# Second half of the preceding tokens multiplied unscaled, constants on ScalarE's queue, last 16 down blocks in dead features' place

### What does this kernel compute?

```
xn = x * rsqrt(mean(x*x) + eps) * rms_w
f = sigmoid(xn Wf + bf);  z = (xn Wz) * sigmoid(xn Wzg);  h_t = f_t h_(t-1) + z_t
y = (silu(xn Wga) * (xn Wgb) * h) Wout + b + x
x1 = layernorm(x + y)
H = silu(x1 Wg) * (x1 Wu);   out = layernorm(x1 + H Wd)
```

### What was edited?

The first two products, of the first and the second half by the same weight, run slice by slice beside the second half's sums of squares. All second-half products take `rw`, which is x times rms_w in bf16 without the root, made by VectorE (even slices) and ScalarE (odd slices) from `xs[1]` as it lands; ScalarE copies the row of 1/root to `rrow`, and VectorE multiplies each such product by it (`scale`). `xnorm` of the second half stays, for the steps. The list of direct products alternates the halves. The five constants are issued on ScalarE's queue ahead of its work; the own tokens' loads wait for eight products. Some `xnorm` and `xsum` of the own tokens move to other steps, the first weight sums ahead of step 0. The last 16 down blocks are loaded during group (1, 1) into `wl`, the place of `hh[0]`, have 128 taken off in group (1, 2), and the last group runs j outside. The layer norm's root reads the variance with eps as its bias, and the last tile is normalised by ScalarE (768 columns) and VectorE (1280).

The core of the diff (declarations of tiles and semaphores are left out in part):

```
@@ -30,10 +30,11 @@
-DIRECT = ((0, 0, PF), (0, 0, PZG), (0, 0, PZ), (0, 1, PF), (0, 1, PZG), (0, 1, PZ), (1, 0, PF), (1, 1, PF),
+DIRECT = ((0, 0, PF), (0, 1, PF), (0, 0, PZG), (0, 1, PZG), (0, 0, PZ), (0, 1, PZ), (1, 0, PF), (1, 1, PF),
@@ -217,6 +219,8 @@
+    rw = [at("rw0", [128, 8, 512], BF16, 88), at("rw1", [128, 8, 512], BF16, 170)]
+    rrow = at("rrow", [128, 512], F32, 178)
@@ -236,6 +240,7 @@
+    scaled = [tA[0], tB[0], tA[1], tB[1]]
@@ -243,6 +248,7 @@
+    wl = [at(f"wl{b}", [128, 2048], BF16, 4 * b) for b in range(16)]
@@ -251,6 +257,7 @@
+    epv = at("epv", [128, 1], F32, M + 1.8125)
@@ -339,13 +353,12 @@
                 for c in range(8):
+                    if n == 2 and c == 0:
+                        sy.wait_ge(s_mm, 8)
...
                                  in_=d_xf[n // 2][n % 2, :, 2 * c:2 * c + 2, :]).then_inc(s_xs[n % 2][c], 16)
-                if n == 0:
-                    for dst, src in ((rmv, d_rms), (fbv, d_fb), (gscv, d_gsc), (uscv, d_usc), (idb, d_idb)):
-                        sy.dma_start(out=dst[:], in_=src).then_inc(s_c, 16)
@@ -371,6 +384,12 @@
             for tt in range(NTT):
+                if tt == NTT - 1:
+                    sy.wait_ge(s_nm, 2 * tt + 1)
+                    sy.dma_start(out=d_out[tt * 128:(tt + 1) * 128, 0:LAST], in_=yb[:, 3, 0:LAST]).then_inc(s_st, 16)
+                    sy.wait_ge(s_nv, 1)
+                    sy.dma_start(out=d_out[tt * 128:(tt + 1) * 128, LAST:D], in_=yb[:, 3, LAST:D]).then_inc(s_st, 16)
+                    break
@@ -381,7 +400,8 @@
-            g.wait_ge(s_xs[0][4], 16)
+            g.memset(epv[:], EPS).then_inc(s_id, 1)
+            g.wait_ge(s_xs[0][3], 16)
@@ -433,8 +453,7 @@
-            for n in range(128):
-                tc, dg, b = n // 64, n // 16 % 4, n % 16
+            for n in range(112):
@@ -447,8 +466,10 @@
-                dst = wd[n % NDN]
-                g.dma_start(out=dst, in_=d_dn[dg, b].rearrange("p a c -> p (a c)")).then_inc(s_wd[n % NDN], 16)
+                g.dma_start(out=wd[n % NDN], in_=d_dn[n // 16 % 4, n % 16].rearrange("p a c -> p (a c)")).then_inc(s_wd[n % NDN], 16)
+                if 80 <= n < 96:
+                    g.wait_ge(s_mm, MM_DN + dn(0, 3, 3) + 1)
+                    g.dma_start(out=wl[n - 80][:], in_=d_dn[3, n - 80].rearrange("p a c -> p (a c)")).then_inc(s_wl, 16)
@@ -473,6 +494,18 @@
+            def direct_k(g, k):
...
+                b, h, m = DIRECT[g]
+                w = DIRECT_W.index((b, m))
+                if h:
+                    x = rw[k // 8][:, k % 8, :]
+                else:
+                    x = xq[0][B11 if k < 8 else B21][:, k % 8, :]
+                ins = t.matmul(psA[:, g % NB, :], wb[w % 4][:, k, :], x, start=(k == 0), stop=(k == 15))
+                if k == 15:
+                    ins.then_inc(s_mm, 1)
@@ -484,21 +517,26 @@
                 for k in range(16):
-                    if g in (0, 3):
-                        t.wait_ge(s_xn, 16 * h + k + 1)
-                    x = xq[0][(B11, B12)[h] if k < 8 else (B21, B22)[h]]
-                    ins = t.matmul(psA[:, g % NB, :], wb[w % 4][:, k, :], x[:, k % 8, :], start=(k == 0), stop=(k == 15))
-                ins.then_inc(s_mm, 1)
+                    direct_k(g, k)
...
             spread(0)
-            direct(0)
+
+            t.wait_ge(s_w[0], 16)
             for c in range(8):
+                for k in (2 * c, 2 * c + 1):
+                    t.wait_ge(s_xn, k + 1)
+                    direct_k(0, k)
+                t.wait_ge(s_rw, c + 1)
+                t.wait_ge(s_ra, c + 1)
+                for k in (2 * c, 2 * c + 1):
+                    direct_k(1, k)
                 stat(1, c)
+            direct(2)
             spread(1)
-            for g in range(1, ND):
+            for g in range(3, ND):
@@ -521,14 +559,14 @@
                 t.wait_ge(s_cb, 5 * q + 4)
-                t.wait_ge(s_xc, 16 if q < Q_OWN else 40)
+                t.wait_ge(s_xc, 20 if q < Q_OWN else 40)
...
                 t.wait_ge(s_cb, 5 * q + 5)
-                t.wait_ge(s_xc, 20 if q < Q_OWN else 40)
+                t.wait_ge(s_xc, 16 if q < Q_OWN else 40)
@@ -557,10 +595,10 @@
                 step(q)
-                if q in (0, 1, 8, 9):
+                if q in (0, 1, 9, 10):
                     for c in range(4):
-                        stat(2 if q < 2 else 3, 4 * (q % 2) + c)
-                if q in (3, 11):
+                        stat(2 if q < 2 else 3, 4 * (q if q < 2 else q - 9) + c)
+                if q in (3, 12):
@@ -696,6 +734,7 @@
+                w = wd[n % NDN] if n < 112 else wl[b]
@@ -705,29 +744,28 @@
-                                   wd[n % NDN][:, k * 512:(k + 1) * 512], start=(b == 0 and k == 0), stop=(b == 15 and k == 3))
+                                   w[:, k * 512:(k + 1) * 512], start=(b == 0 and k == 0), stop=(b == 15 and k == 3))
...
-                elif j == 3:
+                elif j == 3 and n < 112:
...
-                    last = 4 if tc == 1 and dg == 3 else 0
-                    for b in range(16 - last):
+                    if tc == 1 and dg == 3:
+                        t.wait_ge(s_ol, 16)
+                        for j in range(4):
+                            for b in range(16):
+                                down(tc, dg, b, j)
+                        continue
+                    for b in range(16):
...
-                    if last:
-                        t.wait_ge(s_of, 2 * KI + 128)
-                        for j in range(4):
-                            for b in range(16 - last, 16):
-                                down(tc, dg, b, j)
@@ -748,10 +786,19 @@
+            def unscaled(k):
...
+                a.activation(rw[k // 8][:, k % 8, :], xs[1][:, k, :], AF.Identity, scale=rmv[:, k:k + 1]).then_inc(s_ra, 1)
...
-                a.wait_ge(s_mm, g + 1)
-                function((f_sb if m == PF else gate)[b][:, HALF[h]], psA[:, g % NB, :], m, b).then_inc(s_ao, 1)
+                if h:
+                    a.wait_ge(s_sl, g // 2 + 1)
+                    src = scaled[g // 2 % 4][:]
+                else:
+                    a.wait_ge(s_mm, g + 1)
+                    src = psA[:, g % NB, :]
+                function((f_sb if m == PF else gate)[b][:, HALF[h]], src, m, b).then_inc(s_ao, 1)
@@ -785,35 +832,44 @@
                     a.wait_ge(*consumed(q - 2, "C22" if name == "M3" else "C11"))
+                else:
+                    a.wait_ge(s_vo, 4)
...
 
+            for dst, src in ((rmv, d_rms), (idb, d_idb), (fbv, d_fb), (gscv, d_gsc), (uscv, d_usc)):
+                a.dma_start(out=dst[:], in_=src).then_inc(s_c, 16)
+            a.wait_ge(s_id, 3)
...
                 squares(1, c)
+                unscaled(2 * c + 1)
             root(1)
-            for g in (0, 1, 3, 4, 6, 7, 8, 9):
+            direct(0)
+            a.wait_ge(s_rb, 2)
+            a.activation(rrow[:], psB[:, 1, :], AF.Copy).then_inc(s_rr, 1)
+            for g in (1, 2, 3, 6, 7, 8, 9):
...
                 copies(q, "M4")
-                if q in (0, 1, 8, 9):
+                if q in (0, 1, 9, 10):
                     for c in range(4):
-                        squares(2 if q < 2 else 3, 4 * (q % 2) + c)
+                        squares(2 if q < 2 else 3, 4 * (q if q < 2 else q - 9) + c)
...
                 piece(q, "C21")
-                if q in (2, 10):
+                if q in (2, 11):
...
             def ln_root(n, i):
-                a.wait_ge(s_vs, vs(n, 2))
-                a.activation(lst[:, i, 1:2], lst[:, i, 0:1], AF.Sqrt).then_inc(s_rt, 1)
+                a.wait_ge(s_vs, vs(n, 1))
+                a.activation(lst[:, i, 1:2], agg[:, i, 1:2], AF.Sqrt, bias=epv[:, 0:1]).then_inc(s_rt, 1)
@@ -825,6 +881,10 @@
                 a.wait_ge(s_vs, vs(n, 7))
+                if n == 2 * NTT - 1:
+                    a.activation(yb[:, j, 0:LAST], yb[:, j, 0:LAST], AF.Identity, bias=lst[:, j, 3:4],
+                                 scale=lst[:, j, 2:3]).then_inc(s_nm, 1)
+                    return
@@ -907,7 +967,7 @@
                 dst = xq[n // 2][(B11, B12)[n % 2] if k < 8 else (B21, B22)[n % 2]]
-                if k == 0:
+                if k % 4 == 0:
@@ -942,11 +1002,30 @@
+            def unscaled(k):
...
+                v.wait_ge(s_xs[1][k // 2], 16)
+                v.tensor_scalar(rw[k // 8][:, k % 8, :], xs[1][:, k, :], rmv[:, k:k + 1], None, ALU.mult).then_inc(s_rw, 1)
...
+            def scale(g):
...
+                i = g // 2
+                v.wait_ge(s_mm, g + 1)
+                v.wait_ge(s_rr, 1)
+                if i >= 4:
+                    v.wait_ge(s_ao, d_ao(2 * (i - 4) + 1))
+                v.tensor_mul(scaled[i % 4][:], psA[:, g % NB, :], rrow[:]).then_inc(s_sl, 1)
...
-                v.wait_ge(s_mm, g + 1)
+                if h:
+                    v.wait_ge(s_sl, g // 2 + 1)
+                    src = scaled[g // 2 % 4][:]
+                else:
+                    v.wait_ge(s_mm, g + 1)
```

(101 more changed lines are left out.)

13 lines of the change are left out of this document (8 added, 5 removed).

### What did one profiled run look like?

The page is one execution under the profiler, slowest core; times in us unless marked ns, Lnnn a source line. Parts: engine busy times, 40 slices in busy tenths (PEclk is TensorE's granted clock), DMA queues, the critical chain, the costliest instruction groups (busy, mean ns, idle before and its releaser), DMA issues.

```text
span 2187.3 us, 30511 instructions; the slowest of 8 cores (2184.2 to 2187.3 us)
## 1 busy us (share of the span) xinstructions
PE 2135.9 (98%) x10184; PEld 975.9 (45%) x10184; DVE 1355.3 (62%) x2091; ACT 429.2 (20%) x634; POOL 227.1 (10%) x406
## 2 busy tenths in 40 slices
PE   4999999999999999999999999999999999999997
PEld 2444444444444444444444444444444444444443
DVE  4578787667666665876767676767676433333333
ACT  3323222222222220012222222222222100001001
POOL 0000000101010100000000000100000112111110
PEclk9999999999999999999999999999999999999999
DMA  9777656687778765223323232323232574466444
GB/s 250 112 114 130 91 79 93 83 113 101 110 101 115 103 90 141 75 98 107 106 89 107 90 109 87 109 88 109 87 109 89 183 264 148 154 202 222 152 151 150
DMA packets 85509, 268.44 MB, mean 123 GB/s; under 512 B 9328, under 2 KB 25712, under 8 KB 84080
## 3 DMA queue, kind: packets, MB, share of 16 engines
q0 software_dynamic: 57600, 209.74, 43.6%
q1 hardware_dynamic: 27760, 56.75, 8.3%
...
HBM read 255.97 MB, written 18.87 MB: 126 GB/s over the span
## 4 chain that ended last, share of the span: by engine, by line
PE 92%; DVE 4%; DMA 2%; issue 1%; ACT 0%; SPq 0%; DVEq 0%; ACTq 0%; POOLq 0%
PE psA L506 66%; PE psA L707 19%; PE psA L612 4%; PE psA L490 2%; PE psA L642 1%; DMA xs<-x_pre_fm 1%; DVE xq L912 1%; DMA ut<-x_own 1%; DVE hj L937 1%; DMA wb<-wdn 0%; PE psB L595 0%; DMA bc<-down_sc 0%; DVE xq L918 0%; PE psB L474 0%; DVE tB L997 0%
## 5 line engine op out<-in xcount | busy, mean ns | idle before, releaser
L506 PE MATMUL psA<-xl,fc 128*128 128x512 bf16 x2480 | 555.3, 379 | 0.0
L506 PE MATMUL psA<-xq,wc 128*128 128x512 bf16 x2440 | 547.2, 379 | 4.4 <-ACT tB L788 2.2
L506 PEld LDWEIGHTS psA<-xl,fc 128*128 128x128 bf16 x2480 | 242.7, 98 | 292.6
L506 PEld LDWEIGHTS psA<-xq,wc 128*128 128x128 bf16 x2440 | 238.4, 98 | 293.4 <-issue 6.7
L707 PE MATMUL psA<-wb,hh 128*128 128x512 bf16 x1648 | 360.9, 379 | 1.8 <-DVE yb L1298 1.2
L707 PEld LDWEIGHTS psA<-wb,hh 128*128 128x128 bf16 x1648 | 161.0, 98 | 197.0 <-issue 3.2
L506 PE MATMUL psA<-xl,wb 128*128 128x512 bf16 x992 | 234.2, 379 | 0.0
L506 PE MATMUL psA<-xq,wb 128*128 128x512 bf16 x976 | 230.4, 379 | 0.0
L1124 DVE TENSOR_SCALAR wb<-wb 128x2048 bf16<-128x2048 bf16 x103 | 71.3, 700 | 222.2 <-DMA wb<-wdn 214.5
L506 PEld LDWEIGHTS psA<-xl,wb 128*128 128x128 bf16 x992 | 97.1, 98 | 117.0
L435 POOL DMA_DIRECT2D wb<-wgu x124 | 66.7, 542 | 765.4 <-PE psA L506 350.6
...
## 6 DMA issues: line engine op xcount, KB each, us to landing
wb<-wgu POOLq DMA_DIRECT2D x128, 512.0 KB, 4.2
wb<-wdn POOLq DMA_DIRECT2D x103, 512.0 KB, 3.6
wb<-wf POOLq DMA_DIRECT2D x32, 512.0 KB, 9.2
wb<-wzg POOLq DMA_DIRECT2D x32, 512.0 KB, 8.4
wb<-wz POOLq DMA_DIRECT2D x32, 512.0 KB, 8.3
wd<-wdn POOLq DMA_DIRECT2D x25, 512.0 KB, 3.7
xs<-x_pre_fm SPq DMA_DIRECT2D x16, 512.0 KB, 14.9
xs<-x_own_fm SPq DMA_DIRECT2D x16, 512.0 KB, 13.2
```

The source lines that it names most:

```text
L506: ins = t.matmul(psA[:, bank, :], w(k), x[:, k, :], start=(first and k == 0), stop=(k == 7), skip_group_check=True)
```

### How long did it take before?

| | |
|---|---|
| median of 3 runs | 2188.38 us (2187.87 to 2188.53) |
| the profiled execution | 2188.79 us |
| its span (slowest core, 7) | 2187.3 us; all cores 2184.2 to 2187.3 |
| TensorE busy | 2135.9 us |
| VectorE busy | 1355.3 us |
| ScalarE busy | 429.2 us |
| HBM read | 255.97 MB |

### What was predicted before the run?

TensorE, busy 2135.9 of 2187.3 us, bounds the kernel; only its idle time can be won. Head 7.2, direct phase 2.2, middle 0.4 and tail 7.0 sum to 16.8, giving 2172.0 profiled, 2171.6 median; range 2166.5 to 2179.

### Did it help?

The edit saved 0.67% of the run time.

The kernel after takes 2173.6 us in the median of four executions (2172.9 to 2173.8), the kernel before 2188.1 in the same comparison (2186.5 to 2188.5): a ratio of 0.9933, 95% interval 0.992 to 0.9947, 0.67% faster. The forecast was 2171.6 with a range of 2166.5 to 2179.0: direction and range held, the point was 2.0 us too fast. The profiled execution took 2172.87 with a span of 2171.3.

A forecast was written before the change was run, and what follows sets the result against it.

The forecast's parts named there:

- the 1.4 us of delay at the front: Head: the five constants, now ahead of the first token loads, delay the front by 1.4 us (0 to 2.5).
- the late-weight rival: Head: the third product's weight needs the first's 13.0 us, to 44.2; 2.7 us lost, 2174.3 in all; chance 0.12.
- the 2.18 stall: Steps behind the direct products: TensorE's stall because VectorE brings the third weight sum late; it goes, 2.2 us won.
- the 0.3 us in hand for S5: Step 1: VectorE ends S5 at 46.3 after the third product's start, TensorE needs it at 46.6.
- The wait ahead of step 21: Step 21's first product waits for S4 of the own tokens: 1.8 us lost (0 to 3).
- the four others: Middle steps: four TensorE waits on ScalarE behind a late VectorE, 2.2 us together, should go.
- The idle VectorE: Tail: the last tile meets an idle VectorE at 2171.5 instead of 2177.04, 5.5 us won.
- The root chain: Tail: one small instruction leaves the chain of the root, 0.3 us won.
- the split normalising: Tail: 768 columns on ScalarE beside 1280 on VectorE save 1.4 us, less 0.2 for a longer last transfer.
- the wait of 1.91: Tail: TensorE's wait for four down blocks, 1.91 us, goes; it ends at 2171.4.
- Slower rival: From step 0: ScalarE, in order, waits for own tokens' loads; at 10 us a pair, 2222 in all; chance 0.03.
- The loads rival: Head: loads bound it; second half's last pair at 46 instead of 38.6 leaves nothing of 7.2, 2178.8; chance 0.05.

The follow-up runs named there:

- e1: The kernel after, with the five constants issued by SP between the two halves again: 2173.1 us, ratio 0.9927.
- e2: The kernel after, with POOL releasing the first weight at the sixth pair of the first half instead of the fourth: 2170.9 and 2171.4 us, ratio 0.992.
- e8: The kernel after, with the first weight released by the fifth pair, as in the kernel before: 2171.6 and 2172.3 us, ratio 0.9925.
- e10: e9, with ScalarE also making the even slices' unscaled operands of the first three pairs: 2169.1 us, ratio 0.9913.
- e9: The kernel after, with first weight released by the fifth pair, step 21 not waiting for S4, S5 made ahead of S4: 2169.1 us, ratio 0.9912.
- e4: The kernel after, with the own tokens' normalising and sums back in their old steps: 2174.8 us, ratio 0.9934.
- e6: The kernel after, with ScalarE alone normalising the last tile again, in two pieces: 2174.1 us, ratio 0.9936.
- e5: The kernel before, with the tail's part of the change alone: 2182.9 us, ratio 0.9973.

### Why was the prediction right, and where it was not?

- **Head, the step that failed.** Forecast: the third product at 41.5, 7.2 us won; measured 42.6 and 6.0. The step that failed is the 1.4 us of delay at the front. The first half's last pair lands 3.2 us later and VectorE starts 2.9 later. Two things share the engines with that pair, the constants and a weight released one pair earlier; either one undone brings the pair back to 19.6 to 19.9 (e1, e2, e8), and only moving the weight back turns that into time (e2, e8), as VectorE needs the constants. The constants, to which the 1.4 were given, cost 0.5; the weight, which had no term, costs 2.4. The prediction used the rule of the Trainium skill ("Trainium Kernel Development and Optimization", Key Constraints) that all queues' DMAs run on the same 16 engines for the constants alone. e1, e2 and e8 agree with that rule for the weight too: a transfer moved ahead on POOL's queue delays the loads of SP's.
- **Smaller terms in the head.** The unscaled multiply costs VectorE 1.71 - 2 x 0.664 = 0.38 us instead of 0.34 and ScalarE 0.71 instead of 0.6. From the third product to step 0 it is 35.4 us, as forecast. The third product's weight lands at 38.4 in the mean, ahead of the 39.6 to 44.2 of the forecast, and TensorE does not wait for it: the late-weight rival fell. With the head on time (e8), VectorE no longer sets the start either (e10).
- **Steps 0 and 1, in part luck.** 2.3 us won of a forecast 2.2: the 2.18 stall is gone. But the 0.3 us in hand for S5 was not there: S5 is late by 0.3 us on six cores and by more on two, so that only 1.8 (24.66 to 22.85) come from the stall. The other 0.5 is the clock that had fallen behind it on three cores of the profiled execution, 3 x 1.32 / 8, which no term had. With the earlier head of e8 S5 is later still, and making it ahead of S4 wins 0.8 there (e9).
- **Middle.** The wait ahead of step 21 was foreseen with 1.8 and measured 1.69, the four others went. The net of 1.0 instead of 0.4 is the hidden 0.16 of each wait (e4).
- **Tail.** 6.9 of a forecast 7.0, by terms that missed both ways. The idle VectorE gives its share (3.7 us of waiting down to 0.1). The root chain gives 0.16 instead of 0.3, the split normalising some 0.2 instead of 1.2 (e6), so that 10.1 us and not 8 to 9 lie behind the last matmul. The down stage gives 2.8 instead of 1.9, of which the tail's edits alone give 2.2 (e5); besides the wait of 1.91, some at the start of that stage are gone or shorter, up to 1.3 us on a core before, none in the profiled execution of the kernel after, and 0 to 1.6 in other kernels here without a pattern. What decides them was not tried and stays open.
- **Slower rival.** Nothing of it: the first eight pairs of the own tokens land between 71 and 96 on core 4, and ScalarE does not hold anyone up by waiting for them. The loads rival fell with the window of 0.70, and the second half's last pair at 37.5 in the mean.
- **Slips in the working.** The first five chances add up to 0.95 and not 0.94. The 84.15 is the end of a matmul's record, 0.16 behind the place of the next, so the head's 7.2 was 7.1 in the terms of the table. The row that it takes for a nearly idle TensorE has it busy for 2.05 of 4.50 us. And "176 products" are 176 matmuls, eleven products.
